# Numerator of a linear attention: four 64x64 matmuls a chunk, or one 128x128 matmul with a block-diagonal kv of 130 columns

### What does this kernel compute?

```python
x = x + xattn(layernorm(x), ctx, ctx)      # 8 heads of 64 channels
#   qh = softmax over the 64 channels of a head, kh = softmax over the 2048 positions
#   kvs = einsum('bnhd,bnhe->bhde', kh, vh); out = einsum('bnhd,bhde->bnhe', qh, kvs)
x = x + lora_moe(layernorm(x))             # 4 experts of rank 16, top 2, gates by softmax
```

### Which lines change?

The two heads of a tile are put on the diagonal of one matrix of 128 rows and 2 x 65 = 130 columns, with zeros off the diagonal; a chunk is then a single matmul with all 128 channels and all 128 positions. `kv_sb` grows to 130 columns a buffer, is filled with zeros, and its columns 64 (upper 64 partitions) and 129 (lower) with ones. ACT copies each head to its own block, in two instructions, so `kv_copied` counts two for a tile. Chunk j of a group goes to bank j // 2, at column 0 or 130; DVE reads and writes accordingly.

```diff
-        kv_sb = sb("kv_sb", [P, 2, DH + 2])
+        kv_sb = sb("kv_sb", [P, 2, 2 * (DH + 1)])
...
-            pool.memset(kv_sb[:], 1.0).then_inc(kv_ones_made, 1)
+            pool.memset(kv_sb[:], 0.0).then_inc(kv_zeroed, 1)
+            pool.wait_ge(kv_zeroed, 1)
+            for h in range(2):
+                den = h * (DH + 1) + DH
+                pool.memset(kv_sb[h * DH:(h + 1) * DH, :, den:den + 1], 1.0).then_inc(kv_ones_made, 1)
+                pool.wait_ge(kv_ones_made, h + 1)
...
-                    pe.wait_ge(kv_copied, t + 1)
+                    pe.wait_ge(kv_copied, 2 * t + 2)
...
-                    for h in range(2):
-                        d = slice(h * DH, (h + 1) * DH)
-                        for half in range(2):
-                            n = slice(half * DH, (half + 1) * DH)
-                            mm = pe.matmul(num_ps[n, h, j * (DH + 1):(j + 1) * (DH + 1)],
-                                           x_sb[d, t % 4, c * P + half * DH:c * P + (half + 1) * DH],
-                                           kv_sb[d, t % 2, 0:DH + 1], start=True, stop=True, skip_group_check=True)
+                    at = j % 2 * 2 * (DH + 1)
+                    mm = pe.matmul(num_ps[:, j // 2, at:at + 2 * (DH + 1)], x_sb[:, t % 4, c * P:(c + 1) * P],
+                                   kv_sb[:, t % 2, :], start=True, stop=True, skip_group_check=True)
...
-                    act.wait_ge(kv_ones_made, 1)
-                act.activation(kv_sb[:, t % 2, 0:DH], kv_ps[t % 2][:, 1:DH + 1], ACT.Copy,
-                               scale=rz[:, t % 2:t % 2 + 1]).then_inc(kv_copied, 1)
+                    act.wait_ge(kv_ones_made, 2)
+                for h in range(2):
+                    d = slice(h * DH, (h + 1) * DH)
+                    act.activation(kv_sb[d, t % 2, h * (DH + 1):h * (DH + 1) + DH], kv_ps[t % 2][d, 1:DH + 1], ACT.Copy,
+                                   scale=rz[d, t % 2:t % 2 + 1]).then_inc(kv_copied, 1)
...
-                dve.tensor_tensor(attnT[:, g, :].rearrange("p (k b d) -> p b k d", b=2, d=DH),
+                dve.tensor_tensor(attnT[:, g, :].rearrange("p (b k d) -> p b k d", b=2, d=DH),
```

More of the change, by code:

```diff
@@ L185, in xattn_lora_moe_kernel @@
         lo_made = sem("lo_made")
+        kv_zeroed = sem("kv_zeroed")
         kv_ones_made = sem("kv_ones_made")
@@ L367, in spread_kmax @@
                 pe.wait_ge(kmax_made, t + 1)
-                after(pe, kv_copied, t - 1)
+                after(pe, kv_copied, 2 * t - 2)
                 pe.transpose(kv_ps[t % 2][:, P:2 * P], kmax[:, t % 2:t % 2 + 1].to_broadcast([P, P]),
@@ L429, in fold_squares @@
                 pe.wait_ge(sq_made, 2 * t + 2)
-                after(pe, kv_copied, min(t + 2, NT))
+                after(pe, kv_copied, 2 * min(t + 2, NT))
                 after(pe, row_made, min(t + 4, NT))
@@ L687, in kv_recip @@
                 dve.wait_ge(kv_done, 4 * t + 4)
-                after(dve, kv_copied, t - 1)
+                after(dve, kv_copied, 2 * t - 2)
                 for h in range(2):
```

### Where does the old version spend its time?

The page is one execution under the profiler, slowest core; times in us unless marked ns, Lnnn a source line. Parts: engine busy times, 40 slices in busy tenths (PEclk is TensorE's granted clock), DMA queues, the critical chain, the costliest instruction groups (busy, mean ns, idle before and its releaser), DMA issues.

```text
span 486.2 us, 22143 instructions
## 1 busy us (share of the span) xinstructions
PE 421.9 (87%) x9576; PEld 355.3 (73%) x9576; DVE 379.2 (78%) x1045; ACT 307.5 (63%) x404; POOL 359.5 (74%) x341
## 2 busy tenths in 40 slices
PE   5659988999889798889969989989897899998975
PEld 5648777777768677778757767778775778787864
DVE  2488869798967959797976979899695989975864
ACT  1277877776774567775946768586674868695410
POOL 0359989797885958886966878898595878996610
PEclk9558989999998989998998999999898999999987
DMA  8997978799896979998987999999897998644347
GB/s 302 413 386 207 316 248 276 229 313 340 299 325 222 294 263 325 295 334 275 369 274 238 317 281 320 304 365 269 292 305 248 345 304 300 236 176 177 133 173 260
DMA packets 38993, 137.94 MB, mean 284 GB/s; under 512 B 4208, under 2 KB 6384, under 8 KB 38768
## 3 DMA queue, kind: packets, MB, share of 16 engines
q1 hardware_dynamic: 38896, 136.52, 82.3%
HBM read 102.95 MB, written 33.55 MB: 281 GB/s over the span
## 4 chain that ended last, share of the span: by engine, by line
PE 72%; issue 10%; DVE 6%; DMA 4%; SPq 3%; POOL 3%; ACT 2%; DVEq 0%; POOLq 0%
PE num_ps L404 16%; PE kv_ps L384 14%; PE raw_ps L421 12%; PE delta_ps L476 10%; PE delta_ps L477 6%; PE kv_ps L436 5%; DMA ctx_sb<-in_ctxt_dram 4%; PE raw_ps L452 4%; PE kv_ps L441 2%; PE kv_ps L369 1%; DVE y_sb L712 1%; POOL ek_sb L310 1%; DVE attnT L703 1%; SPq L234 1%; PE raw_ps L462 1%
## 5 line engine op out<-in xcount | busy, mean ns | idle before, releaser
L322 POOL TENSOR_TENSOR y_sb<-attnT,y_sb 128x512 f32<-128x512 f32 x128 | 164.3, 1283 | 61.3 <-DVE attnT L703 60.4
L310 POOL TENSOR_TENSOR ek_sb<-ctx_sb,kmax_row 128x512 f32<-128x512 f32 x128 | 167.5, 1310 | 38.4 <-ACT kmax_row L509 37.3
L712 DVE TENSOR_TENSOR y_sb<-delta_ps,y_sb 128x512 f32<-128x512 f32 x128 | 87.6, 685 | 48.6 <-PE delta_ps L477 47.6
L404 PE MATMUL num_ps<-kv_sb,x_sb 64*64 64x65 f32 x4096 | 95.6, 230 | 14.9 <-issue 10.0
L384 PE MATMUL kv_ps<-ctx_sb,ek_sb 128*64 128x65 f32 x2048 | 97.5, 238 | 9.6 <-issue 8.9
L421 PE MATMUL raw_ps<-w_sb,y_sb 128*64 128x69 f32 x2048 | 91.4, 228 | 15.6 <-issue 15.6
L404 PEld LDWEIGHTS num_ps<-kv_sb,x_sb 64*64 64x64 f32 x4096 | 76.6, 139 | 30.6 <-issue 15.7
L628 DVE TENSOR_REDUCE max_n<-ctx_sb 128x32 f32<-128x512 f32 x128 | 86.5, 677 | 11.0 <-DMA ctx_sb<-in_ctxt_dram 11.0
L384 PEld LDWEIGHTS kv_ps<-ctx_sb,ek_sb 128*64 128x64 f32 x2048 | 77.5, 143 | 21.7 <-issue 10.7
L703 DVE TENSOR_TENSOR attnT<-num_ps,rden 128x512 f32<-128x512 f32 x128 | 88.5, 692 | 4.5
L421 PEld LDWEIGHTS raw_ps<-w_sb,y_sb 128*64 128x64 f32 x2048 | 77.9, 140 | 17.6 <-issue 17.0
(11 more groups left out here) (66 smaller groups left out, 486.0 us busy)
## 6 DMA issues: line engine op xcount, KB each, us to landing
ctx_sb<-in_ctxt_dram SPq DMA_DIRECT2D x64, 520.0 KB, 5.6
x_sb<-in_x_dram SPq DMA_DIRECT2D x64, 512.0 KB, 6.2
y_sb<-in_xt_dram SPq DMA_DIRECT2D x64, 512.0 KB, 6.4
out_dram<-y_sb SPq DMA_DIRECT2D x60, 512.0 KB, 6.2
out_dram<-y_sb SPq DMA_DIRECT2D x8, 256.0 KB, 3.8
sq_a<-in_bt_dram SPq DMA_DIRECT2D x1, 1024.0 KB, 15.9
w_sb<-in_wt_dram SPq DMA_DIRECT2D x1, 552.0 KB, 9.3
cst<-in_consts_dram SPq DMA_DIRECT2D x1, 145.0 KB, 2.3
```

The costliest lines, as they stand in the source:

```text
L310: pool.tensor_tensor(ek_sb[:, t % 2, chunks(g), :].rearrange("p (a b) c -> p a b c", b=2), ctx_sb[:, t % 4, 2 * g:2 * g + 2, 1:P + 1, :].r ...
L322: pool.tensor_tensor(y, attnT[:, g, :], y, ALU.add).then_inc(x1_made, 1)
L404: mm = pe.matmul(num_ps[n, h, j * (DH + 1):(j + 1) * (DH + 1)], x_sb[d, t % 4, c * P + half * DH:c * P + (half + 1) * DH], kv_sb[d, t % 2, ...
L712: dve.tensor_tensor(y, delta_ps[i % 2][:].rearrange("p (j t c) -> p t j c", j=2, t=2), y, ALU.add).then_inc(out_made, 1)
```

### How long did it take before?

| | us |
|---|---|
| median of 2 runs (481.81 and 492.86) | 487.33 |
| the profiled execution, its own time | 488.02 |
| its span, first to last instruction | 486.2 |
| PE matmuls busy | 421.9 (87%) |
| PE weight loads busy | 355.3 (73%) |
| DVE busy | 379.2 (78%) |
| POOL busy | 359.5 (74%) |
| ACT busy | 307.5 (63%) |

### What was expected?

PE was taken as the bound, slowed by late instruction blocks and half-speed clock. 488.0 - 25.8 (14 pairs) + 4.5 (other groups) + 0.5 (small edits) + 6 (remaining losses) = 473 us, range 461 to 486.

### Faster or slower?

The edit saved 4.5% of the run time.

| us | before | after |
|---|---|---|
| median, and the runs from lowest to highest | 489.33 (481.81 to 497.77, 10 runs) | 462.28 (461.90 to 464.29, 11 runs) |
| the profiled execution; its span | 488.02; 486.2 | 461.90; 460.0 |

The ratio is 0.9546, with a 95% interval of 0.9508 to 0.9585: the changed kernel is faster by 4.5%. The ratio goes by the fast runs alone, those within 1.5% of the fastest of their kernel; medians, and differences taken from them, are of all runs. The forecast was 473 us with a range of 461 to 486; the time lies at its low end.

The account below looks back on a forecast made before the run.

Parts of the forecast that it names:

- The block reading: PE's instructions come by DMA in blocks of some 252; late ones stop PE, 32.9 us of gaps; 52 packets after.
- PE's own pace: 23.30 us per two tiles: From 417.56 to 440.86 us PE is always busy; those 23.30 us were taken as its pace for two tiles.
- 59.4 us are lost: From 55.24 to 440.86 us, 14 pairs of tiles took 385.6 us against 326.2 at PE's own pace.
- Who is next: After PE: DVE at most 11.8 us a tile, PE 11.65 now and 12.85 after; DMA engines come nearer, 328 GB/s needed.
- A group after: +0.30 us: On PE, a numerator group costs 0.30 us more in the mean, lower end +0.25; 38 us over 128 groups.
- Losses that stay: I take 6 of the 59: Late blocks where DMA engines are full and one or two half-speed pieces on PE would still cost 6 us.
- The other 16 groups, +4.5: Groups outside the 14 pairs: 16 x 0.30 us, some at half clock, less one gap, add 4.5 us.
- the small edits, +0.5: Two kv copies on ACT at 0.3 us each, hidden except at the start, and three memsets: 0.5 us added.
- The sum: From the profiled 488.0 us, pairs, other groups, small edits and remaining losses add up to 473 us.
- Rival 1: The DMA engines become the bound at 315 GB/s, 26.7 us a pair of tiles: 481 us; chance 0.23.
- Rival 2: PE's gaps stay, so the groups' 38 us are paid and nothing comes back: 526 us; chance 0.08.
- Rival 3: Loads on PE are not hidden behind longer streams, 0.22 us a record, another 102 us: 575 us; chance 0.03.

Follow-up runs that it names:

- e5: Kernel before, with y_sb loads (from the ninth tile on) and output stores cut to one chunk of eight: 442.68 us, ratio 0.9026.
- e6: Changed kernel with each chunk's matmul cut into four of 32 positions, PE again at 19152 instructions: 501.02 us, ratio 1.0243.
- e9: e6 with y_sb loads (from tile 8 on) and output stores cut to one chunk of eight as well: 475.30 us, ratio 0.9772.
- e8: Changed kernel with the numerator kept as four 64x64 matmuls a chunk, so only the other edits remain: 490.51 us, ratio 1.0006.
- e2: Changed kernel with y_sb loads and output stores cut as in e5: 461.53 us, ratio 0.9493.
- e10: Changed kernel streaming only 65 of the 130 columns from the second tile on: 460.12 us, ratio 0.947.
- e3: Changed kernel with 48 more PE instructions a group that only wait on a semaphore set long before: 815.04 us, ratio 1.6759.

### Why was the prediction right or wrong?

- **What bounds the kernel.** The block reading held: the count of 52 packets came as forecast, and e5, e6 and e9, and the place of every gap at the edge of a block, bear out that late blocks, not waits, made the gaps. They were 35.2 us, not 32.9: the prediction added the three rows that it showed, and three smaller ones stand below them. The Trainium skill (Runtime: NRT & Kernel Launch, section Instruction fetch mechanics) has the block of 256 that 24 packets for 6144 instructions give; that its boundary is mostly hidden fits the changed kernel, with no gap in 354 us, and not the one before, with 35.2 us.
- **"PE's own pace: 23.30 us per two tiles"; "59.4 us are lost" failed.** The stretch was taken at the end, where DVE had 57 instructions in it; a pair in the middle of the changed kernel has 66. e5 shows what the kernel before does when nearly no block is late: 24.37 us a pair. DVE is next in line there: PE waits 0.58 us a pair for it; of the rest of the 1.07 us, 0.18 may be the place (25.66 against 25.48 us in the changed kernel), and what is left is not shown. So 14 x 1.07 = 15 of the 59.4 us were not there to be had by PE. "Who is next" had DVE at 11.8 us a tile against PE's 11.65 and drew nothing for the kernel before from it. That the sum did not suffer is luck rather than merit of that step: the pair after was built on PE alone, and PE alone sets it.
- **A group after: +0.30 us, somewhat too much.** Measured +0.27 ahead of `kv` (forecast +0.32) and +0.17 ahead of `spread_kmax` (+0.23), about +0.25 in the mean, the lower end. The term that was off is the step: I took 0.118 between the load's row and the row of 256 columns; it is 0.112, the load's own. The pair came out at 25.66 us (forecast 25.7), since a pair in the middle is a little longer than at the end; at the same place it is 25.48 against 23.30, 2.18 / 8 = 0.27.
- **"Losses that stay: I take 6 of the 59" failed.** Measured: none. I took a gap to shrink by the 3.1 us that a block lasts longer, which left the longest; no gap stayed, and there was no piece at half clock from 61 to 415 us. It was a near thing: the longest delay, 8.2 us, was as long as a block.
- **The other 16 groups, +4.5, and the small edits, +0.5, were too high.** The span outside the pairs grew by 1.46 + 0.46 = 1.9 us. The two copies of kv took 307 ns each, so half of the partitions saved nothing as I had it; but they stayed hidden (e8: 1.0006).

```profile
L563 ACT ACTIVATE kv_sb<-kv_ps,rz 64x64 f32<-64x64 f32 x64 | 19.7, 307 | 5.2 <-DVE rz L696 4.4
```

- **The sum.** 473.2 - 6 (losses) - 3.1 (outside the pairs) - 2.3 (14 pairs 357.5, not 359.8) = 461.8 us, against 461.9 of the profiled execution. All three terms were sized too high, so that the time came out at the edge of the range.
- **Rival 1, the DMA engines become the bound:** fell. They moved 336 GB/s in a pair of tiles, as much as PE asked for, and PE waited for no transfer. e2 moves less and takes the same time.
- **Rival 2, the gaps stay:** fell for this change. What it rests on is real all the same: the 38 us forecast as the groups' price show as 18.9 us where late blocks no longer count (e2 against e5): +0.25 us a group is 32 us over 128 groups, and the slower pair of e5 hides 15 of it.
- **Rival 3, loads not hidden:** fell, with a step of 0.112 us; e10 shows that it is the streams that hide.

### What carries over to other kernels?

Where an engine stands still for "issue" with an even period, divide its instruction count by the instruction queue's packets, and work out how long a block of instructions lasts: here it had to last some 7 us beside full transfers. Fewer and larger matmuls can then win although they cost the array more time, and the same change loses where the transfers are light: 27 us gained here by the medians (22 by the ratio), 18.9 us lost with the transfers cut. Measure the pace of the engine next in line before all of a stall is booked as gain.

### What did the runs show of the hardware that was not expected?

- A wait on PE for a semaphore set long before is dear: 57 ns for each instruction of that kind (e3), more than half of a 0.11 us step.
- The times spread less with the gaps gone: 2.4 us over 11 runs of the changed kernel, 16 us over 10 of the one before.
- 65 or 130 streamed float32 columns under a load of 128 made almost the same group: 0.93 and 0.98 us (e10).
- The clock did not go by the length of a single gap. Gaps of up to 1.8 us left it at full speed in e6's profiled run; in the kernel before, PE ran at half speed from 218.9 to 222.0 us, right after a gap of 1.16 us that ended at 218.84:

```profile
218.90:222.00 3.10, 3.10 (x60) 2.85 (x60) 1.91 (x5) 1.06 (x1) 1.07 (x2) 0.50 0.79 291
```

- A packet of 256 instructions had ended 1.2 to 1.7 us before PE went on with its block, at each of the 96 gaps.
